# An attention block in split float32: where three half tiles of the output projection, their sums and one reload stand

## What was changed

In filled groups half tile 3 moves from unit 14 to unit 15, that is between the last transposes and the last values; in split groups half tile 0 moves there. The sums of half tiles 0 to 2 move from the end of VectorE's step to its beginning (the step numbers 12, 14, 16 stay); sum 3 stays at the end of the last step. The reload of hT starts its first two pairs of slices when V has read four of eight slices, and waits for V's end only before the other two; the K projection at a boundary is spread over later units.

```diff
@@ sp_reload
-            eng.wait_ge(s_proj, 6 * n + 1)
+            eng.wait_ge(s_vk, n - 1)
             eng.wait_ge(s_hst, 32 * QT * b1)
             for q in range(KT // 2):
+                if q == KT // 4:
+                    eng.wait_ge(s_proj, 6 * n + 1)
                 for z in range(2):
                     eng.dma_start(hT[z]...).then_inc(s_hl[q], 16)
@@
-        K_LAST = (3, 4, 5, 6, 7, 9, 11, 13)
-        WO_AT = (8, 10, 12, 14)
+        K_LAST = (5, 6, 7, 9, 10, 11, 13, 14)
+        WO_AT = (8, 10, 12, 15)
@@ pe_attention
                 if fill and u in WO_AT:
                     pe_wo(eng, n, WO_AT.index(u), True, o_direct)
+            if not fill:
+                pe_wo(eng, n, 0, False, o_direct)
             pe_values(eng, n, QT - 1)
@@ pe_qv
                 m = mm3(eng, bank[1][:], sl(w_v, lambda t: t[:, k, :]), sl(hT, lambda t: t[:, k, :]), k == 0, k == KT - 1)
+                if k == KT // 2 - 1:
+                    m.then_inc(s_vk, 1)
@@ p1_pe (both loops of split groups)
-                pe_attention(eng, n - 1, K_SPLIT, False, False)
-                for half in range(8):
+                pe_attention(eng, n - 1, K_SPLIT, False, False, o_direct=False)
+                for half in range(1, 8):
@@
+        WO_SUM = (12, 14, 16)
@@ dve_attention
             for s in range(EARLY + 1, UNITS + LAG):
+                if fill and s in WO_SUM:
+                    if s == WO_SUM[0]:
+                        eng.wait_ge(s_acc0, b + 1)
+                    dve_wo(eng, n, WO_SUM.index(s))
                 if s < UNITS:
                     dve_mask(eng, n, s)
...
-                if fill and s - 4 in WO_AT:
-                    if s - 4 == WO_AT[0]:
-                        eng.wait_ge(s_acc0, b + 1)
-                    dve_wo(eng, n, WO_AT.index(s - 4))
+                if fill and s == UNITS + LAG - 1:
+                    dve_wo(eng, n, FILL - 1)
```

More of the change, by code:

```diff
@@ L386, in adaln_block @@
         s_ws = [sem(f"s_ws{j}") for j in range(NC)]
-        s_dv = sem("s_dv"); s_dk = sem("s_dk"); s_do = sem("s_do"); s_dq = [sem(f"s_dq{c}") for c in range(KT // 2)]
+        s_dv = sem("s_dv"); s_dk = sem("s_dk"); s_do = sem("s_do"); s_vk = sem("s_vk"); s_dq = [sem(f"s_dq{c}") for c in range(KT // 2)]
         def bank_free(eng, n, name):
```

## The computation

```python
h = _layernorm(x) * (1 + ca) + sa
q = _rope((h @ wq).reshape(B, S, 32, 128)); k = _rope((h @ wk).reshape(B, S, 8, 128))
v = (h @ wv).reshape(B, S, 8, 128)
scores = jnp.einsum('bqhgd,bshd->bhgqs', qg, k) * sm_scale
allowed = (j <= i) & (j > i - 256)
attn = jax.nn.softmax(jnp.where(allowed, scores, neg))
out = jnp.einsum('bhgqs,bshd->bqhgd', attn, v).reshape(B, S, 32 * 128)
x = x + ga * (out @ wo)
h = _layernorm(x) * (1 + cb) + sb
x = x + gb * _L0_ffn_ref(h, ...)
```

## Baseline

| | |
|---|---|
| time, median of 3 | 2821.82 us (2821.45 to 2822.23) |
| profiled execution, its span | 2825.52 us, 2823.7 us |
| TensorE busy | 2648.3 us (94%) |
| VectorE, ScalarE, GpSimd busy | 1596.0 (57%), 1159.7 (41%), 277.2 us (10%) |
| mean granted TensorE clock | 0.983 |
| group 3 (split): last values begin | 320.81 us, after 2.07 us of idle time |
| group 3 (split): transposes of lx begin | 340.92 us, after 1.41 us of idle time |

### Its profile

How to read it: one execution, slowest core, us unless ns; L and a number is a source line. 1 busy time by engine, 2 the same in 40 slices (tenths; PEclk the granted TensorE clock), 3 DMA queues, 4 the chain that set the end, 5 groups by cost and what they waited for, 6 DMA issues and landing times.

```text
span 2823.7 us, 40736 instructions
## 1 busy us (share of the span) xinstructions
PE 2648.3 (94%) x12889; PEld 2169.0 (77%) x12889; DVE 1596.0 (57%) x4139; ACT 1159.7 (41%) x2582; POOL 277.2 (10%) x132
## 2 busy tenths in 40 slices
PE   5799999999999999999999999999999999998999
PEld 2477777787888888887788888887888888876777
DVE  3366676565655565555655555555655555556543
ACT  3255555444344444333344443333333333335341
POOL 2133322233000000000000000000000000002112
PEclk8799999999999999999999999999999999999999
DMA  7786555567544443345643344445444444333211
GB/s 283 280 286 211 206 198 184 202 223 270 221 165 156 171 147 135 143 149 198 227 168 137 136 153 149 149 149 192 181 156 149 156 156 149 134 128 126 90 75 53
DMA packets 171883, 482.85 MB, mean 171 GB/s; under 512 B 14672, under 2 KB 56976, under 8 KB 170512
## 3 DMA queue, kind: packets, MB, share of 16 engines
q1 hardware_dynamic: 166544, 462.79, 45.5%
q10 hardware_dynamic: 5248, 18.91, 1.8%
HBM read 368.37 MB, written 113.28 MB: 171 GB/s over the span
## 4 chain that ended last, share of the span: by engine, by line
PE 76%; issue 9%; DVE 6%; DMA 4%; ACT 3%; POOL 2%; SPq 0%; DVEq 0%; ACTq 0%; POOLq 0%
PE bank L591 24%; PE bank L593 23%; PE bank L592 23%; PE bank L657 4%; DVE rotated L973 1%; POOL w_q_lo L555 1%; POOL w_o_lo L555 1%; DMA hT_lo<-hT_lo_scratch 1%; DMA stage<-in_wk 1%; DMA stage<-in_wo 1%; DMA stage<-in_wv 1%; DVE acc L989 1%; DVE pT_lo L1026 1%; DVE prob L1012 1%; ACT pT_hi L880 1%
## 5 line engine op out<-in xcount | busy, mean ns | idle before, releaser
L591 PE MATMUL bank<-w_o_hi,qo_hi 128*128 128x512 f32 x1024 | 410.7, 401 | 30.7 <-DVE acc L989 30.5
L591 PE MATMUL bank<-hT_hi,w_q_hi 128*128 128x512 f32 x1024 | 400.6, 391 | 0.2 <-DVE swapped L970 0.2
L593 PE MATMUL bank<-w_o_hi,qo_lo 128*128 128x512 f32 x1024 | 400.2, 391 | 0.0
L592 PE MATMUL bank<-w_o_lo,qo_hi 128*128 128x512 f32 x1024 | 400.0, 391 | 0.0
L592 PE MATMUL bank<-hT_lo,w_q_hi 128*128 128x512 f32 x1024 | 398.9, 390 | 0.0
L593 PE MATMUL bank<-hT_hi,w_q_lo 128*128 128x512 f32 x1024 | 398.9, 390 | 0.0
L1002 DVE CUSTOM_DVE_ANT_0 prob<-bank,mask_t 128x384 f32<-128x384 f32 (+2 forms) x512 | 231.6, 454 | 234.5 <-issue 113.5
L812 ACT ACTIVATE prob<-prob,nbias 128x384 f32<-128x384 f32 (+2 forms) x512 | 273.5, 534 | 139.3 <-DVE nbias L1002 132.2
L1026 DVE TENSOR_TENSOR pT_lo<-bank,pT_hi 128x384 fp32r<-128x384 f32 (+2 forms) x512 | 229.5, 448 | 166.1 <-ACT pT_hi L880 156.0
L880 ACT ACTIVATE pT_hi<-bank 128x384 fp32r<-128x384 f32 (+2 forms) x512 | 206.5, 405 | 280.8 <-PE bank L657 274.9
L969 DVE TENSOR_TENSOR rotated<-bank,cos_t 128x512 f32<-128x512 f32 x160 | 110.7, 692 | 318.1 <-ACT swapped L796 315.5
(11 more groups left out here) (190 smaller groups left out, 4738.1 us busy)
## 6 DMA issues: line engine op xcount, KB each, us to landing
w_q_hi<-w_q_hi_scratch SPq DMA_DIRECT2D x96, 512.0 KB, 8.3
w_q_lo<-w_q_lo_scratch SPq DMA_DIRECT2D x96, 512.0 KB, 8.8
w_o_hi<-w_o_hi_scratch SPq DMA_DIRECT2D x96, 512.0 KB, 7.5
w_o_lo<-w_o_lo_scratch SPq DMA_DIRECT2D x96, 512.0 KB, 8.2
stage<-in_wq SPq DMA_DIRECT2D x32, 512.0 KB, 5.5
acc<-in_wmod SPq DMA_DIRECT2D x32, 512.0 KB, 6.0
stage<-in_wo SPq DMA_DIRECT2D x32, 512.0 KB, 5.1
w_q_hi_scratch<-w_q_hi SPq DMA_DIRECT2D x32, 512.0 KB, 6.7
```

What stands on the lines that cost most here:

```text
L591: eng.matmul(o, st[0], mv_[0], start=start, stop=False)
L592: eng.matmul(o, st[0], mv_[1], start=False, stop=False)
L593: return eng.matmul(o, st[1], mv_[0], start=False, stop=stop)
```

## Measured

New time over old: 0.9692, so faster.

The changed kernel takes 2735.14 us (median of 4 runs, 2734.06 to 2735.65) against 2821.86 us before: a ratio of 0.9692, 95% interval 0.9675 to 0.9709. The profiled execution has a span of 2733.8 us, 89.9 us less than before.

The account below looks back on a forecast made before the run. The prediction took TensorE to bound the kernel where the change acts, with its idle stretches removable. Its sum was 2821.8 - 30 (sums) - 29 (low parts) - 7 (boundaries) + 2 (split groups) = 2758 us, forecast as 2760 us, range 2751 to 2782.

Parts of the forecast that it names:

- the two stretches: TensorE's idle waits in 25 filled groups, for a sum and a low part, go: about 30 us and 29 us.
- 7 us there: At the boundaries 11.2 us of waiting for hT should go, less more waiting for normalised rows: -7 us.
- The forecast cost, more waiting for normalised rows: At the boundaries, units without K work will wait more for normalised rows; counted within the -7 us.
- +2 us: Split groups together: groups 0 to 3 lose about 0.7 us each, groups 4 to 6 gain almost nothing.
- The forecast wait of half tile 4 behind the K rotation: In groups 4 to 6 half tile 4 waits for its bank; this takes most of their 2.07 us.
- The prediction's way to a slower kernel: Early sums in VectorE's step delay softmax 2.9 us in each of 25 groups: 2830 us; slower by over 0.2%: 0.03.

## Review

### Why the prediction was wrong

The kernel became 87 us faster mainly because TensorE no longer stands idle twice in each of the 25 filled groups, once for the sum of half tile 1 and once for the last low part: that gave 3.14 us in a group away from the boundaries between batches, and about 76 us in all 25. The earlier reload and the later K units at the boundaries gave 11 us, and the split groups about nothing. The prediction named these causes, and sized the first too small.

**What was right.** It was said that TensorE bounds the kernel, that the wait of half tile 2 for the sum of half tile 1 and the wait of the last values for the last low part both go in all filled groups, and that the two moves don't take from each other. The waits for the last low parts fell from 43.8 to 0.4 us, and those for sums in the filled groups are gone but for 0.7 us in the last group. With the sums moved alone the 20 filled groups away from the boundaries took 32.5 us less, with half tile 3 moved alone 30.4 us, with the whole change 62.8 us.

**The step that failed.** The prediction priced the two stretches at their bracketed idle time, 1.25 and 1.17 us, which made 59 us over 25 filled groups. They were worth 3.14 us together in a group, 62.8 us in the 20 groups away from the boundaries; with 3.1 us in the group before the last, some 3 us in the last, and 7.1 us in the three groups before a boundary (measured with the reload and the K units there as before) that is about 76 us. This mis-sized term is the main cause of the miss, about 17 of the 25 us between the forecast of 2760 and the measured 2735 us.

The brackets of the trace count idle time from the modelled end of the instruction before; but the next instruction, had it been ready, would have started before that end. A block of three transposes is listed with 0.49 us, yet what follows it unhindered starts 0.24 us after it. So each stretch held 0.24 us more than its bracket: half tile 2 started 1.73 us behind its transposes and 0.24 us after the change, the last values 1.66 us behind theirs, against 0.25 us where nothing waits. The rest, some 0.2 us, lay around the waits: the last values passed in 2.19 us behind the wait and in 2.04 us without it, and half tile 1, which waited shortly for the sum of half tile 0, took 0.15 us less from its transposes to its end. In the totals one sees the same: in the 20 filled groups away from the boundaries, where TensorE's granted clock was 1.00 (2.4 GHz) before and after, its busy time fell by 14.4 us with the same matmuls, because the time up to that modelled end counts as busy. Over the whole span it fell by 20.3 us; there the clock at the boundaries and in the split groups, below, has a part too.

The Trainium skill, page "TensorE: Matmul & The Clock Gate", section "Step-by-step: what each phase is for", has this rule: the drain of one matmul overlaps the fill of the next, so a stream costs its columns alone and an isolated matmul its drain too. The trace agrees: in a stream, 128x512 matmuls are listed with 391 ns and start 0.23 us apart.

**The boundaries.** The prediction put 7 us there beyond the filled groups' gain. Putting the reload and the K units back cost 10.9 us, so this term was 4 us too small. The two moves gave the other 7.1 of the three groups' 18.0 us, less than elsewhere, because half tile 2 had waited only 0.54 to 0.62 us for the sum there. The wait for hT went from 11.2 to 0.4 us. The forecast cost, more waiting for normalised rows, is there: 0.70 and 0.51 us in group 15. What it left out is the clock: in the kernel before, the granted clock fell to 0.50 (1.2 GHz) at or right behind each of the three waits for hT, at the second for 6.8 us from the middle of its 3.96 us on, and in the changed kernel no stretch between 440 and 2490 us was granted less than 1.00. How the 4 us divide between the clock and the rest is not shown.

**The split groups.** The prediction said +2 us: 0.7 us lost in each of groups 0 to 3, nearly nothing won in groups 4 to 6. The sum came out at +7.4 - 6.2 = +1.2 us, but by other steps. The forecast wait of half tile 4 behind the K rotation is there, 1.57 us in each group. The transposes of lx came 0.4 us later in group 2, not 0.7. What was missing is the clock. In the kernel before, the 2.07 us of idle time ahead of the last values were followed by a stretch at the lower clock in groups 4 to 6; with half tile 0 in front of the values it is gone. The same stretch of group 5, before and then after the change (its length, busy us and instructions of TensorE, its weight loads, VectorE, ScalarE and GpSimd, then the granted clock, DMA share and GB/s):

```profile
559.00:562.70 3.70, 3.69 (x9) 2.93 (x10) 0.00 (x0) 0.00 (x0) 0.00 (x0) 0.54 0.00 0
```

```profile
563.00:567.00 4.00, 4.00 (x19) 3.32 (x18) 0.56 (x2) 1.14 (x2) 0.00 (x0) 1.00 0.00 0
```

The last values took 3.75 us from their start to the next half tile in group 5 before, and 2.21 us in group 2, where the clock had stayed up: 1.54 us. So groups 4 to 6 won 2.07 us each, about 1.5 of it from the clock. That is one execution: in the runs with the sums alone and with half tile 3 alone, whose split groups are as before, the clock fell in two of these three groups, which took 234.6 us instead of 236.2.

In groups 0 to 3 the idle stretch didn't go but moved to the lx transposes and grew to 2.3 us; there the clock fell in all four, where before it had fallen in one of them, behind its last values. With half tile 0 of these four groups put back, their time fell by 7.1 us. This too is one execution: in the run with the boundaries as before, which has the same code for these four groups, the clock fell behind the lx transposes in two of them, and they took 325.1 us instead of 328.4. The two in which it didn't fall, groups 0 and 2, took 81.52 and 80.13 us, 0.5 and 0.4 us more than before. So the move itself cost about 0.4 us there, and the clock added about 1.6 us where it fell. Over these executions the split groups' sum is nothing, give or take some 2 us.

**The rest.** 1.3 us until group 0 and some 3 us behind group 31 were not forecast. The stretch until group 0, which the change doesn't touch, lies between 135.7 and 138.9 us in six kernels, and the profiled execution of the kernel before, at 2825.52 us, was 3.7 us longer than the median of its runs; so these microseconds are put down to no part of the change.

**The opposite case.** The prediction's way to a slower kernel was that a sum at the head of VectorE's step holds back the softmax by a whole half tile. It did not: in group 18 VectorE waited 0.74 us for half tile 1, and the mask behind it read scores which TensorE makes only after that half tile. The last normalisation ended 0.5 us before its transposes began.

### What to carry to other kernels

Price a wait of a pipelined engine by the distance of two starts, with the wait and in a place without it, and not by the idle time that the trace brackets: here that was 1.49 against 1.25 us and 1.41 against 1.17 us, in one group after another. Work that an engine has to do anyway hides a round trip through two other engines if it stands between the two calls; before moving it, look at what starts behind the later call, for in the groups with the lx transposes the same move lost about 0.4 us where the clock stayed up and about 2 us where it fell. Then read the granted clock behind every idle stretch that goes, moves or grows, in more than one execution: in the last three split groups it made about 1.5 of the 2.07 us that each of them won.

### What the runs showed of the hardware that was not expected

TensorE's granted clock went to 0.50 (1.2 GHz) at the end of, or right behind, idle stretches of about two microseconds, but not of each. In the kernel before it did so at the 2.07 us ahead of the last values in groups 1, 4, 5 and 6 and not in groups 0, 2 and 3; in the changed kernel at the 2.3 to 2.4 us ahead of the lx transposes in all of groups 0 to 3. With the boundaries as before and the same code for these groups, it did so at the same 2.3 to 2.4 us in groups 1 and 3 and not in groups 0 and 2. So whether the clock falls at such a stretch differs between executions. At the stretches of 1.17 and 1.25 us in the 20 filled groups away from the boundaries it never fell.

In the run with half tile 3 moved alone group 4, where the clock stayed at 1.00 behind its 2.07 us, took 77.19 us, and groups 5 and 6, where it fell, 78.76 and 78.69 us: 1.5 us each, from one kernel and one execution.
